# First normalisation of a transformer layer: statistics in one piece, two wide passes, spread transposes, later table loads

## What was changed

- VectorE takes a tile's statistics in one piece, then copies the banks of the tile before (before: one copy after four of the eight `bn_stats`, one after all eight, ahead of the aggregate). It copies two banks of an even tile and three of an odd one; ScalarE copies the rest (before: two and two). The K rotation (`rope`) moves behind the statistics of tiles 6, 10, 14.
- ScalarE normalises in two passes of 2048 columns, the copies of the tile before between them.
- The transposes of tiles 4 to 15 are made one bank at a time after every fourth matmul (before: a whole tile after matmul 15 and one after matmul 31).
- The load of tile 0 is issued first, `iden` and `tri` behind it, tiles 1 to 3 then; VectorE waits for `tri` only after the normalisation; the first weight block is issued when tile 1 has landed.
- ScalarE's copies for V are placed after, not before, the normalisation of their tile.

```diff
+def by_dve(n):
+    return 2 + n % 2
 ...
-        def tile_transposes(n):
+        def tile_transposes(n, q):
             src = xsn[x_fill(n)[0]]
-            for q in range(4):
-                e.wait_ge(s_xn, 4 * n + q + 1)
...
+            e.wait_ge(s_xn, 2 * n + q // 2 + 1)
+            if n and q < by_dve(n - 1):
+                e.wait_ge(s_evd, evacs_dve(n - 1) + q + 1)
+            elif n:
+                e.wait_ge(s_eva, evacs_act(n - 1) + q - by_dve(n - 1) + 1)
...
-                if ci == 15 and n < 6:
-                    tile_transposes(4 + 2 * n)
+                if ci % 4 == 3 and n < 6:
+                    tile_transposes(4 + 2 * n + ci // 16, ci % 16 // 4)
...
-            if n < 6:
-                tile_transposes(5 + 2 * n)
...
# ScalarE, normalise
-            for ch in range(4):
-                if ch == 2:
-                    between()
-                if ch:
-                    e.wait_ge(s_xn, 4 * n + ch)
-                nc.scalar.activation(xsn[b][:, ch * 1024:(ch + 1) * 1024],
...
+            nc.scalar.activation(xsn[b][:, 0:2048], xs[b][:, 0:2048], AF.Identity,
+                                 bias=negmr[p], scale=rstd[p]).then_inc(s_xn, 1)
+            between()
+            e.wait_ge(s_xn, 2 * n + 1)
+            nc.scalar.activation(xsn[b][:, 2048:4096], xs[b][:, 2048:4096], AF.Identity,
+                                 bias=negmr[p], scale=rstd[p]).then_inc(s_xn, 1)
...
         def evac_xnT(n):
-            for q in (2, 3):
+            for q in range(by_dve(n), 4):
...
# ScalarE, order
         for n in range(NT):
-            if n in (8, 12):
-                evac_vT(UNIT_NO[(0, "V", 0, (n - 8) // 4)])
-            if n in (10, 14):
-                evac_v(UNIT_NO[(0, "V", 0, (n - 10) // 4)])
...
             normalise(n, between)
+            if n in (8, 12):
+                evac_vT(UNIT_NO[(0, "V", 0, (n - 8) // 4)])
+            if n in (9, 13):
+                evac_v(UNIT_NO[(0, "V", 0, (n - 9) // 4)])
+        evac_xnT(NT - 1)
         evac_vT(UNIT_NO[(0, "V", 0, 2)])
-        evac_xnT(NT - 1)
...
# VectorE
-        e.wait_ge(s_tri, 16)
         for n in range(NT):
+            stats(n)
             if n in (6, 10, 14):
                 rope(UNIT_NO[(0, "K", 0, (n - 6) // 4)])
...
+            if n:
+                for q in range(by_dve(n - 1)):
                     evac_xnT(n - 1, q)
-            stats(n, between)
...
         rope(UNIT_NO[(0, "K", 0, 3)])
+        e.wait_ge(s_tri, 16)
...
# SyncE's queue
+        load_x(0)
         e.dma_start(iden[:, :], iden_d[:, :]).then_inc(s_iden, 16)
-        for n in range(4):
+        e.dma_start(tri[:, :], tri_d[:, :]).then_inc(s_tri, 16)
+        for n in range(1, 4):
             load_x(n)
-        e.dma_start(tri[:, :], tri_d[:, :]).then_inc(s_tri, 16)
...
# GpSimd's queue, weight blocks
+            if b == 0:
+                e.wait_ge(s_x[1], 16)
```

More of the change, by code:

```diff
@@ L101, in unit_ticks, with evacs_dve, evacs_act @@
     return 7, first, min(NTICK, 16 + 5 * u)
+def by_dve(n):
+    return 2 + n % 2
+def evacs_dve(n):
+    return sum(by_dve(m) for m in range(n))
+def evacs_act(n):
+    return 4 * n - evacs_dve(n)
 NH = 39
@@ L270, in tensor_program @@
     def tensor_program(e):
-        def tile_transposes(n):
+        def tile_transposes(n, q):
             src = xsn[x_fill(n)[0]]
-            for q in range(4):
-                e.wait_ge(s_xn, 4 * n + q + 1)
[L275 to L283, removed]
+            e.wait_ge(s_xn, 2 * n + q // 2 + 1)
[3 more added lines that the diff above has]
+                e.wait_ge(s_eva, evacs_act(n - 1) + q - by_dve(n - 1) + 1)
+            for c in range(8):
+                m = nc.tensor.transpose(lnbank[q][:, c * 128:(c + 1) * 128],
+                                        src[:, (q * 8 + c) * 128:(q * 8 + c + 1) * 128],
+                                        iden[:, :])
+            m.then_inc(s_tp, 1)
         def score(step):
@@ L422, in tensor_program @@
         for n in range(4):
-            tile_transposes(n)
+            for q in range(4):
+                tile_transposes(n, q)
         for n, (k, c, hh, g) in enumerate(UNITS):
@@ L429, in tensor_program @@
             if k == 0 and c == "K":
-                e.wait_ge(s_evd, 2 * (4 * g + 4))
-                e.wait_ge(s_eva, 2 * (4 * g + 4))
+                e.wait_ge(s_evd, evacs_dve(4 * g + 4))
+                e.wait_ge(s_eva, evacs_act(4 * g + 4))
             for ci in range(NCH):
@@ L499, in normalise @@
             e.wait_ge(s_ag, n + 1)
-            nc.scalar.activation(lnv[p][:, :], agg[p][:, 1:2], AF.Ln,
+            nc.scalar.activation(lnv[p], agg[p][:, 1:2], AF.Ln,
                                  bias=cvals[:, 0:1]).then_inc(s_ln1, 1)
             e.wait_ge(s_ln1, 2 * n + 1)
-            nc.scalar.activation(rstd[p][:, :], lnv[p][:, :], AF.Exp,
+            nc.scalar.activation(rstd[p], lnv[p], AF.Exp,
                                  scale=cvals[:, 1:2]).then_inc(s_ln1, 1)
@@ L506, in normalise @@
             e.wait_ge(s_nm, n + 1)
-            nc.scalar.activation(negmr[p][:, :], nmean[p][:, :], AF.Identity,
-                                 scale=rstd[p][:, 0:1]).then_inc(s_rs, 1)
+            nc.scalar.activation(negmr[p], nmean[p], AF.Identity, scale=rstd[p]).then_inc(s_rs, 1)
             e.wait_ge(s_rs, n + 1)
-            for ch in range(4):
-                if ch == 2:
-                    between()
-                if ch:
-                    e.wait_ge(s_xn, 4 * n + ch)
-                nc.scalar.activation(xsn[b][:, ch * 1024:(ch + 1) * 1024],
-                                     xs[b][:, ch * 1024:(ch + 1) * 1024], AF.Identity,
-                                     bias=negmr[p][:, 0:1],
-                                     scale=rstd[p][:, 0:1]).then_inc(s_xn, 1)
+            nc.scalar.activation(xsn[b][:, 0:2048], xs[b][:, 0:2048], AF.Identity,
[4 more added lines that the diff above has]
+                                 bias=negmr[p], scale=rstd[p]).then_inc(s_xn, 1)
         def evac_xnT(n):
             g, jl = divmod(n, 4)
-            for q in (2, 3):
+            for q in range(by_dve(n), 4):
                 dst = xnT[:, (g * NCH + q * 8) * 512:(g * NCH + q * 8 + 8) * 512].rearrange(
@@ L658, in vector_program, with stats @@
     def vector_program(e):
-        def stats(n, between):
+        def stats(n):
             p = n % 2
@@ L665, in stats @@
             for su in range(8):
-                if su == 4:
-                    between(0)
                 nc.vector.bn_stats(bst[:, 6 * su:6 * (su + 1)],
                                    xs[b][:, 512 * su:512 * (su + 1)]).then_inc(s_bn, 1)
-            between(1)
             e.wait_ge(s_bn, 8 * (n + 1))
@@ L673, in stats @@
                 e.wait_ge(s_rs, n - 1)
-            nc.vector.bn_aggr(agg[p][:, :], bst[:, :]).then_inc(s_ag, 1)
+            nc.vector.bn_aggr(agg[p], bst[:, :]).then_inc(s_ag, 1)
             e.wait_ge(s_ag, n + 1)
-            nc.vector.tensor_scalar(nmean[p][:, :], agg[p][:, 0:1], -1.0, 0.0,
+            nc.vector.tensor_scalar(nmean[p], agg[p][:, 0:1], -1.0, 0.0,
                                     OP.mult, OP.add).then_inc(s_nm, 1)
@@ L871, in vector_program @@
         e.wait_ge(s_cv, 8)
-        e.wait_ge(s_tri, 16)
         for n in range(NT):
+            stats(n)
             if n in (6, 10, 14):
                 rope(UNIT_NO[(0, "K", 0, (n - 6) // 4)])
-            def between(q, n=n):
-                if n:
+            if n:
+                for q in range(by_dve(n - 1)):
                     evac_xnT(n - 1, q)
-            stats(n, between)
-        evac_xnT(NT - 1, 0)
-        evac_xnT(NT - 1, 1)
+        for q in range(by_dve(NT - 1)):
+            evac_xnT(NT - 1, q)
         rope(UNIT_NO[(0, "K", 0, 3)])
+        e.wait_ge(s_tri, 16)
         for n in range(8, NU):
```

## What the kernel has to compute

```python
x = L0_attn_x                      # [8, 2048, 4096] float32, one [2048, 4096] per core
x = x + attn(layernorm(x), Wq, Wk, Wv, Wo)   # 32 query heads, 8 key/value heads of 128, RoPE, causal
x = x + ffn(layernorm(x), A, B, Wr)          # router over 4 experts, top 2, rank-16 deltas
# layernorm: (x - mean) / sqrt(var + 1e-5) over the 4096 columns
```

## Where the time went without the edit

| what | before |
|---|---|
| time, median of 3 runs (range) | 3127.68 us (3125.71 to 3127.91) |
| the profiled execution: its time, its span | 3123.85 us, 3122.3 us |
| TensorE busy share of the span | 92% |
| granted TensorE clock, mean of the cores | 0.978 to 0.979 |
| last transposed tile in `xnT`, next matmul of a unit | 221.08 us from the start |
| 0 to 220 us: ScalarE copy bank to `xnT` (L526), mean | 1.008 us, x32 |
| 0 to 220 us: VectorE copy bank to `xnT` (L684), mean | 0.680 us, x32 |
| load of one tile of x (2 MB), median issue to landing | 9.3 us (min 8.4, max 36.1) |
| bytes moved in 0 to 40 us | 221, then 284 GB/s in the two halves |
| granted clock in the 20 us slices from 100 to 220 us | 0.70 to 0.83 |
| TensorE busy in those slices | 11.1 to 13.8 us of 20 |
| TensorE busy in 240 to 280 us, clock | 39.84 us of 40, 1.00 |

### Its profile

One profiled execution on the slowest core, in us unless ns is written; L12 is line 12 of the kernel. 1 busy time (PEld: TensorE's weight loads), 2 busy tenths in 40 slices (PEclk: granted clock), 3 DMA queues, 4 the chain that ended last, 5 costly groups with the idle time before them and its releaser, 6 DMA issues.

```text
span 3122.3 us, 45393 instructions; the slowest of 8 cores (3116.2 to 3122.3 us)
## 1 busy us (share of the span) xinstructions
PE 2886.8 (92%) x13289; PEld 1306.9 (42%) x13556; DVE 1552.2 (50%) x2529; ACT 1223.6 (39%) x1701; POOL 328.8 (11%) x450
## 2 busy tenths in 40 slices
PE   1669899999999989989989989999999999999997
PEld 1334344444444434434434434444444444444442
DVE  3643477377377367367467457545534213213314
ACT  3650265266266266266266356355520000001000
POOL 0000011110100101101100000001111111111110
PEclk9879999999999999999999999999999999999997
DMA  7522243643634724544553221253448657756754
GB/s 223 196 78 41 34 58 46 84 50 51 83 47 57 80 49 62 69 60 62 61 68 52 35 38 35 51 204 135 143 161 267 230 184 250 233 184 200 243 185 152
DMA packets 109459, 354.36 MB, mean 113 GB/s; under 512 B 12456, under 2 KB 12456, under 8 KB 90024
## 3 DMA queue, kind: packets, MB, share of 16 engines
q1 hardware_dynamic: 62856, 266.45, 24.7%
q0 software_dynamic: 46368, 85.00, 23.0%
HBM read 388.14 MB, written 81.79 MB: 151 GB/s over the span
## 4 chain that ended last, share of the span: by engine, by line
PE 85%; DVE 5%; issue 4%; ACT 3%; DMA 2%; DVEq 0%; ACTq 0%; SPq 0%; POOLq 0%
PE bank L436 40%; PE bank L467 28%; PE bank L293 7%; PE bank L307 7%; DMA tri_sb<-tri 1%; ACT e L554 1%; PE bank L364 1%; DVE bst L668 1%; ACT xsn L515 1%; PE bank L372 1%; PE bank L315 1%; DVE t L704 1%; DVE t L702 1%; DVE q L749 1%; DVE t L701 1%
## 5 line engine op out<-in xcount | busy, mean ns | idle before, releaser
L436 PE MATMUL bank<-xnT,wb 128*128 128x512 bf16 x6035 | 1503.0, 383 | 31.6 <-ACT xnT L526 19.7
L554 ACT ACTIVATE e<-bank,small 128x512 bf16<-128x512 f32 x1088 | 841.6, 776 | 605.6 <-PE bank L293 475.3
L436 PEld LDWEIGHTS bank<-xnT,wb 128*128 128x128 bf16 x6144 | 605.0, 99 | 736.5 <-issue 52.3
L467 PE MATMUL bank<-aoT,wo 128*128 128x512 bf16 x3504 | 839.1, 379 | 4.4 <-issue 0.9
L741 DVE TENSOR_TENSOR esum<-esum,e 128x512 fp32r<-128x512 f32 x840 | 580.8, 691 | 306.1 <-ACT e L554 254.1
L467 PEld LDWEIGHTS bank<-aoT,wo 128*128 128x128 bf16 x3584 | 344.8, 98 | 417.5 <-issue 17.0
L307 PE MATMUL bank<-e,vt 128*128 128x512 bf16 x1021 | 390.8, 383 | 72.8 <-DVE q L749 41.5
L293 PE MATMUL bank<-q,kt 128*128 128x512 bf16 x1088 | 415.7, 382 | 3.3 <-DVE q L717 2.3
L583 ACT ACTIVATE sq<-d 128x512 f32<-128x512 bf16 x124 | 77.8, 627 | 670.4 <-DVE d L788 670.4
L1010 POOL DMA_DIRECT2D wb<-wqkv x192 | 102.3, 534 | 1844.0 <-PE bank L436 1803.9
L762 DVE TENSOR_TENSOR h<-bank,h 128x512 f32<-128x512 f32 x128 | 88.0, 688 | 398.6 <-PE bank L467 392.3
(11 more groups left out here) (81 smaller groups left out, 1171.8 us busy)
## 6 DMA issues: line engine op xcount, KB each, us to landing
wo<-wos SPq DMA_DIRECT2D x128, 1024.0 KB, 4.9
wb<-wqkv POOLq DMA_DIRECT2D x192, 256.0 KB, 9.4
xs<-x SPq DMA_DIRECT2D x16, 2048.0 KB, 9.3
wos<-wo POOLq DMA_DIRECT2D x128, 256.0 KB, 12.9
h<-xt SPq DMA_DIRECT2D x128, 256.0 KB, 5.0
out<-h SPq DMA_DIRECT2D x128, 256.0 KB, 7.4
aod<-q SPq DMA_DIRECT2D x28, 512.0 KB, 2.6
aoT<-aod SPq DMA_DIRECT2D x4, 3584.0 KB, 17.2
```

The source lines that it names most:

```text
L436: m = nc.tensor.matmul(pbank[n % 2], wblk[blk_slot(b)][:, (ci % 8) * 128:(ci % 8 + 1) * 128], xchunk(g, ci), start=(ci == 0), stop=(ci == ...
L467: m = nc.tensor.matmul(pbank[u % 2], wob[u % NW][:, ci * 128:(ci + 1) * 128], src, start=(ci == 0), stop=(ci == NCH - 1))
L554: nc.scalar.activation(ering[step % 4][:, :], sbank[step % 2], AF.Exp, bias=cvals[:, 3:4], scale=cvals[:, 2:3]).then_inc(s_ex, 1)
```

## Forecast, written ahead of the run

The prediction took the first 221 us, before TensorE has all of the transposed input, as the bound: 71 + 88 + 6 = 165 us, 56 us gained, 49 booked; 3079 us, 8 in 10 between 3066 and 3096.

## Measured

New time over old: 0.9841, so faster.

| what | before | after |
|---|---|---|
| time, median of 4 runs (range) | 3126.69 us (3124.71 to 3127.91) | 3077.54 us (3076.29 to 3078.13) |
| ratio to before, 95% interval | | 0.9841 (0.9826 to 0.9857) |
| span, mean of the 8 cores | 3119.2 us | 3071.4 us |
| first projection (unit 0) begins, mean of the cores | 85.1 us | 63.6 us |
| last tile is in `xnT`, mean of the cores | 219.8 us | 174.0 us |

The change gained 49.2 us at the median. The marks of the stage show where: 45.8 us lie ahead of the mark "last tile in `xnT`" (the start of the first matmul of unit 6, which needs that tile), 21.5 of them before unit 0 and 24.3 between. From there to the end a core takes 2899 us before and 2897 after.

What follows compares the result with a forecast made beforehand.

Steps and rivals of the forecast that it cites:

- The stage bounds the kernel and its gain reaches the end: First 221 us: TensorE waits for normalised tiles, then is busy all the time, so what the stage gives back reaches the end.
- The start: tile 4 in `xnT` at 71 us in place of 94: Start of the stage: tile 4 lands at about 57 us and is in `xnT` at about 71, where it was at about 94.
- The sum: Start: tile 3 lands at about 39 us; statistics 5, small operations 2, passes and copies 8, transposes 1; tile 4 follows at 71.
- the wait for the table: Start: VectorE's first statistics wait for `tri` until 42.4 us; without that, unit 0 begins at about 55 us, not 87.15.
- A tile takes 8 us after the change, and 6 us are added for the last loads: Steady part: 8 us a tile in place of 11.5, plus 6 us for tiles 14 and 15, whose loads wait for buffers.
- the 56 of the sum: Whole stage: 71 + 88 + 6 = 165 us in place of 221, 56 us gained.
- the forecast of 49: Whole kernel: 49 us booked of the 56 us gained in the stage, giving 3079 us.
- the 7 us taken off: Whole stage: the step from 56 us gained to 49 booked, because some bubbles will stay.
- its arithmetic: Steady part, busy time per tile after the change: VectorE 7.8 us in all, ScalarE 7.2 with two passes in place of four.
- The way to the other side: Steady part: bank-wise transposes stop TensorE, loads stay short of bandwidth, a tile takes 15 us, 3136 us; slower given 0.02.

## Looking back

### Why the prediction was right

The change gained 49.2 us (3126.69 to 3077.54, ratio 0.9841, 0.9826 to 0.9857). The main cause is VectorE's new order, which takes a tile's statistics out from behind the transposes of the tile before. In the kernel before, in the stretch from the first projection to the last tile, VectorE waited 41.4 us for transposed banks with half of the next tile's statistics still to do; after the change it waits 7.3 us, and the stretch is 110.3 us in place of 134.6. Two comparisons show the cause:

- With the start changed and the transposes of whole tiles in both kernels, the old order took 135.4 us for that stretch and waited 39.6 to 43.7 us for banks (over the cores), the new order 111.5 us and 12.3 to 15.1 us. The two differ besides in the wide passes, which alone could not be told from the change, and in the place of ScalarE's copies for V.
- With the old order alone put back into the changed kernel (copies in the middle of and behind the statistics, the rotation ahead of them, two banks each) it took 3103.83 us, 26.3 us more, and the stretch 138.8 us. So everything but VectorE's order gained nothing in that stretch (the old order took 135.4 us without the rest). This run has a second wait beside the first: 26.5 us for banks and 27.6 us for the projection that the rotation reads, whose last matmuls stand behind spread transposes. In the kernel before, the rotation waited 2.7 us. The gain over the kernel before is thus mainly the statistics' place ahead of the copies; the rotation's place matters because the transposes are spread.

The second cause is the earlier start, which alone brought the kernel before to 3105.5 and 3106.1 us, some 21 less.

- **The stage bounds the kernel and its gain reaches the end.** Right. Mean of the cores, the last tile is in `xnT` 45.8 us earlier and the spans are 47.8 us shorter. The difference is about what the end-to-end marks vary by between the kernels (2897 to 2901 us behind the stage).
- **The start: tile 4 in `xnT` at 71 us in place of 94.** The sum came out, 73 on the profiled core, partly by luck. Tile 4 landed at 53.4 us, not at 57, and took 19.7 us from there, not 14. The first projection was put at 55 us and begins at 63.6, for ScalarE copies the last banks of tile 3 only after its first pass over tile 4; that was on the way to tile 4, whose own transposes stand between the matmuls of this projection. And the prediction put the early start down to the wait for the table: moving that wait alone brings the first projection from 85.1 to 73.1 us (and the kernel to 3114.0, ratio 0.9969). The other half came from the order of the loads and the held-back weights: 64.1 us, as tile 4 then lands at 53 us and not at 61. The traces put nearly all of these 8 us down to the weights, which until then took 16.3 us of the DMA engines' time when issued early and 8.8 when held back.
- **A tile takes 8 us after the change, and 6 us are added for the last loads.** The mechanism was right, VectorE and TensorE waiting in turn; the sizes were low. From 73 to 175.2 us the eleven tiles took 9.3 us each. 11.3 us of that is VectorE's wait for tile 14, which cannot load before tile 12 has left its buffer; it had been booked at 6. Without it a tile takes 8.3 us. The stage ended at 175.3 us on the profiled core, predicted 165, so it gained 45.8 us and not the 56 of the sum. That the forecast of 49 fits the measured 49.2 so well is luck in part: the 7 us taken off were for unnamed bubbles, and 3 us more of the gain lie outside the stage, about 2 of them behind it.
- **Which part of the change ends the turns.** Here the prediction was silent, and its arithmetic was misleading: it added up how long each engine would be busy per tile, as if wide passes and the third bank for VectorE made the difference. With four passes of 1024 columns put back the kernel took 3079.71 us, and with the transposes of whole tiles put back 3078.0 and 3079.4: neither can be told from the change. Busy sums bound a tile from below. In the kernel before, from 87 to 222 us, VectorE was busy 78.0 of 135 us, ScalarE 89.3 and TensorE 85.1: for twelve tiles no engine needed more than 7.4 us each, and a tile took over 11. What filled the rest was the order.
- **The way to the other side: transposes at every fourth matmul stop TensorE, the loads stay short, a tile takes 15 us and the time is 3136 us.** It did not come, and its price was too low by its own terms: eleven tiles of 15 us from 71 us on end at 236, 15 us later than before, so at 3143 us. With VectorE's new order the spreading costs nothing (the last tile comes at 174.0 us with it and 173.2 without). With VectorE's old order it is in line with the fear, in small: 138.8 us for the stretch with spread transposes and wide passes, 135.4 without either. The earlier start did not run into the loads beyond the first four tiles, for with it alone the stretch kept its old length.
- **The parts do not quite add.** To the last tile the start alone gains 20.3 us, the steady changes alone 31.3, both 45.8. The steady changes speed the first four tiles by 5.5 us only where x is already there.

Left open: how the gain of VectorE's new order divides between the statistics in one piece, the rotation behind them and the third bank, each changed only together with the others; whether the place of ScalarE's copies for V helps; and, by a run of its own, that the held-back weights and not the order of the loads made tile 4 land earlier.

### What to carry to other kernels

Where in one stage every engine is idle a third of the time or more, follow one item through them and look for a step of item n+1 that stands, in program order, behind a wait for item n; take that step out ahead of the wait before making any engine faster. When the work that is waited for is moved on another engine (here the transposes, in between the matmuls), look again at every step that waits on that engine: one that cost nothing, like the rotation, may become the next long wait. A load that nobody needs yet can delay the ones that are needed: look at when each early load lands and what the other queues moved until then, not only at which semaphore ended the first wait. And a sum of busy times per item is a lower bound, good for what a stage can reach, not for why it does not.

### What the runs showed of the hardware

- **TensorE's clock at the end of the stage.** In all four kernels with transposes spread between the matmuls, the 16 matmuls behind the stage took 3.61 us on every core that has all 16 on record (0.22 us apart, the 2.4 GHz level). In all four with whole-tile transposes they took 5.35 to 5.73 us on average, part of them 0.43 us apart, the 1.2 GHz level. Ahead of them the granted clock was 0.91 in the changed kernel's slice from 160 to 180 us, and 0.68 in the same slice with whole-tile transposes:

```profile
140.00:160.00 20.00, 6.93 (x57) 4.03 (x55) 10.28 (x19) 8.74 (x10) 0.00 (x0) 0.75 0.64 211
160.00:180.00 20.00, 15.69 (x108) 8.65 (x107) 7.97 (x14) 9.76 (x11) 1.05 (x2) 0.91 0.04 5
180.00:200.00 20.00, 20.00 (x98) 9.18 (x96) 4.98 (x8) 1.19 (x2) 2.65 (x6) 1.00 0.63 88
```

  (Busy times of PE, PEld, DVE, ACT, POOL, then granted clock, DMA share, GB/s, of stretches of the changed kernel.) The lowest of the slices shown, 0.75 from 140 to 160 us, is the one in which TensorE waited 12.04 us for a copy of VectorE, which waited for tile 14. The higher clock of the 16 matmuls is worth about 2 us of the time. The Trainium skill ("TensorE: Matmul & The Clock Gate", Wait — 56ns, not 53.3ns?) gives 426.7 ns from one 512-column matmul to the next at 1.2 GHz and 215.7 at 2.4; the traces agree, with weight loads 0.43 us apart at the low level and 32 matmuls in 6.91 us at the high one.
- **A wide pass of ScalarE.** 2048 columns took 2.09 us, 1024 took 1.24: 0.85 us for 1024 more columns, so, as an estimate from these two widths, 0.39 us of each pass does not depend on its width. Two passes saved in a tile are therefore 0.8 us of ScalarE, and in this stage worth nothing that the time shows.
- **Two DMA queues on the same engines.** Until the fifth tile's statistics began, eight weight loads of 256 KB issued at 1.6 us took 26.6% of the DMA engines' time for 2.08 of 15.9 MB, and the tile came at 61.2 us; issued at 20.1 us, they had taken 16.5% for 1.12 MB, and it came at 53.15 (profiled cores; two tables of 32 KB also stood elsewhere in the order of x's queue).
